# Projections as three float16 passes of high and low halves, and modulation gates made in the first body, in a fused adaLN attention and expert kernel

## What was changed

Tiles 9 to 31 are projected with float16 halves. The weights are split once into `w16` (high half by ScalarE in start step 2, low half by GpSimd behind the start stage); `hTA` is split in each body by VectorE into `h16` (`split_h`), and TensorE makes three passes, high times high, high times low of the weights, and low times high. `wqkv` now lies in the space of `AT`. The six VectorE operations on the gates leave the start stage and are spread over the first body as `mod_gates(0)` to `mod_gates(4)`; `gates` moves from ahead of body 2 to ahead of body 3, and SyncE reloads tiles ahead of the store of the modulation.

```diff
--- before.py
+++ after.py
@@ -78,7 +78,8 @@
         modB = sb("modB", [P, B, 2, D])
         idn = sb("idn", [P, P])
         idn16 = sb("idn16", [P, P], F16)
-        wqkv = sb("wqkv", [P, KD, 3 * D])
+        w16 = sb("w16", [P, 2, KD, 3 * D], F16)
+        h16 = sb("h16", [P, 2, KD, P], F16)
         qkvb = sb("qkvb", [P, 3 * D])
         wog = sb("wog", [P, B, KD, D])
         gob = sb("gob", [P, B, D])
@@ -129,6 +130,8 @@
             V16 = sb("V16", [P, 2, len(G16), H, 2, HV], F16)
 
 
+
+        wqkv = AT[:, 0, 0:6, :].rearrange("p s d -> p (s d)").rearrange("p (k n) -> p k n", k=KD)
         wm = EX[:, 0:3, :].rearrange("p a n -> p (a n)").rearrange("p (k n) -> p k n", k=KD)
         mod = AT[0:B, 1, 0:4, :].rearrange("b s d -> b (s d)")
         sgn = AT[0:B, 1, 4:6, :]
@@ -167,6 +170,10 @@
         a_xn = sem("a_xn")
         a_hT_ps = sem("a_hT_ps")
         a_hT = sem("a_hT")
+        h_hi = sem("h_hi")
+        h_lo = sem("h_lo")
+        w_hi = sem("w_hi")
+        w_lo = sem("w_lo")
         a_qk_ps = sem("a_qk_ps")
         a_v_ps = sem("a_v_ps")
         a_qk = sem("a_qk")
@@ -279,7 +286,7 @@
             sp.dma_start(ct[:], cT.rearrange("(k p) b -> p k b", p=P)).then_inc(s_ct, 16)
             sp.dma_start(wm[:, :, 0:2 * D], wm_v[:, :, 0:2 * D]).then_inc(s_modw[0], 16)
             sp.dma_start(idn[:], ident).then_inc(s_w, 16)
-            sp.dma_start(wqkv[:], qkv_wT.rearrange("(k p) n -> p k n", p=P)).then_inc(s_w, 16)
+            sp.dma_start(wqkv, qkv_wT.rearrange("(k p) n -> p k n", p=P)).then_inc(s_w, 16)
             sp.dma_start(xA[:, 1, :], x_v[:, 1, :]).then_inc(s_xA[1], 16)
             sp.dma_start(qkvb[:], qkv_b.rearrange("(a n) -> a n", a=1).to_broadcast([P, 3 * D])).then_inc(s_w, 16)
             sp.dma_start(rp[:], rope).then_inc(s_w, 16)
@@ -295,6 +302,8 @@
                     sp.dma_start(xA[:, t % 2, :], x_v[:, t + 2, :]).then_inc(s_xA[t % 2], 16)
 
             for t in range(5):
+                reload(t)
+            for t in range(5, TPB + 2):
                 reload(t)
             sp.wait_ge(mod_ready, 6)
             sp.dma_start(mod_dram[:, 2 * D:6 * D], mod).then_inc(s_modb, 16)
@@ -304,8 +313,6 @@
             sp.dma_start(modB[:], m6[:, :, SB:CB + 1, :].to_broadcast([P, B, 2, D])).then_inc(s_modb, 16)
             for u in range(2):
                 sp.dma_start(xC[:, u, :], x_v[:, u, :]).then_inc(s_xC[u], 16)
-            for t in range(5, TPB + 2):
-                reload(t)
 
             x1_v = x1_dram.rearrange("(g p) d -> p g d", p=P)
             h2_v = h2_dram.rearrange("(g p) d -> p g d", p=P)
@@ -385,6 +392,9 @@
                                          scale=SCALE).then_inc(b_exp, 1)
             for w in STEPS_A:
                 start(w)
+                if w.s == 2:
+                    act.wait_ge(s_w, 16 * 5)
+                    nc.scalar.copy(w16[:, 0, :, :], wqkv).then_inc(w_hi, 1)
             for w in ALL:
                 body(w)
 
@@ -469,6 +479,8 @@
             spread(1)
             for w in STEPS_A:
                 start(w)
+            pool.wait_ge(w_hi, 1)
+            nc.gpsimd.tensor_tensor(w16[:, 1, :, :], wqkv, w16[:, 0, :, :], ALU.subtract).then_inc(w_lo, 1)
             for w in ALL:
                 body(w)
 
@@ -481,18 +493,21 @@
                 for n in range(2):
                     ins = nc.vector.tensor_copy(mod[:, n * 512:(n + 1) * 512], mod_bank(n))
                 ins.then_inc(mod_ready, 1)
-                dve.wait_ge(mod_ready, 1)
+
+            def mod_gates(k):
+
+                dve.wait_ge(mod_ready, k + 1)
                 m4 = mod.rearrange("b (s d) -> b s d", s=4)
-                nc.vector.tensor_scalar(sgn, m4[:, 0::3, :], 0.0, 2.0, ALU.is_ge, ALU.mult).then_inc(mod_ready, 1)
-                nc.vector.tensor_scalar(m4[:, CB - GA, :], m4[:, CB - GA, :], 1.0, None, ALU.add)
-                dve.wait_ge(mod_ready, 2)
-                nc.vector.tensor_scalar(sgn, sgn, -1.0, None, ALU.add).then_inc(mod_ready, 1)
-                dve.wait_ge(mod_ready, 3)
-                nc.vector.tensor_tensor(m4[:, 0::3, :], m4[:, 0::3, :], sgn, ALU.mult).then_inc(mod_ready, 1)
-                dve.wait_ge(mod_ready, 4)
-                nc.vector.tensor_scalar(m4[:, 0::3, :], m4[:, 0::3, :], 0.25, None, ALU.max).then_inc(mod_ready, 1)
-                dve.wait_ge(mod_ready, 5)
-                nc.vector.tensor_tensor(m4[:, 0::3, :], m4[:, 0::3, :], sgn, ALU.mult).then_inc(mod_ready, 1)
+                if k == 0:
+                    ins = nc.vector.tensor_scalar(sgn, m4[:, 0::3, :], 0.0, 2.0, ALU.is_ge, ALU.mult)
+                elif k == 1:
+                    nc.vector.tensor_scalar(m4[:, CB - GA, :], m4[:, CB - GA, :], 1.0, None, ALU.add)
+                    ins = nc.vector.tensor_scalar(sgn, sgn, -1.0, None, ALU.add)
+                elif k == 3:
+                    ins = nc.vector.tensor_scalar(m4[:, 0::3, :], m4[:, 0::3, :], 0.25, None, ALU.max)
+                else:
+                    ins = nc.vector.tensor_tensor(m4[:, 0::3, :], m4[:, 0::3, :], sgn, ALU.mult)
+                ins.then_inc(mod_ready, 1)
 
             def gates():
 
@@ -561,6 +576,14 @@
                 after(dve, a_hT_ps, t)
                 nc.vector.tensor_scalar(xnA[:], xA[:, t % 2, :], mvA[:, t % 2, 0:1], rsA[:, t % 2:t % 2 + 1],
                                         ALU.subtract, ALU.mult).then_inc(a_xn, 1)
+
+            def split_h(t):
+
+                dve.wait_ge(a_hT, t + 1)
+                after(dve, a_qk_ps, t)
+                nc.vector.tensor_copy(h16[:, 0, :, :], hTA[:]).then_inc(h_hi, 1)
+                dve.wait_ge(h_hi, t - TPB)
+                nc.vector.tensor_tensor(h16[:, 1, :, :], hTA[:], h16[:, 0, :, :], ALU.subtract).then_inc(h_lo, 1)
 
             def add_v(t):
                 dve.wait_ge(a_v_ps, t + 1)
@@ -629,8 +652,11 @@
                         ins = nc.vector.tensor_scalar(hTA[:, k, :], psM[0][:, k * P:(k + 1) * P], modT[:, 1, k, bat:bat + 1],
                                                       modT[:, 0, k, bat:bat + 1], ALU.mult, ALU.add)
                     ins.then_inc(a_hT, 1)
+                    split_h(w.proj)
                 if turn is not None:
                     turned(turn, 0)
+                if w.b == 0:
+                    mod_gates(0)
                 if o is not None:
                     dve.wait_ge(b_pv, max(done[GROUPS * o + g] for g in range(GROUPS)))
                     after(dve, o_ps, o - 1)
@@ -638,6 +664,8 @@
                 split_group(0)
                 if w.proj is not None:
                     add_v(w.proj)
+                if w.b == 0:
+                    mod_gates(1)
                 split_group(1)
                 if c is not None:
                     dve.wait_ge(c_at_ps, c + 1)
@@ -657,8 +685,13 @@
                 split_group(2)
                 if w.rope is not None:
                     squares(w.rope)
+                if w.b == 0:
+                    mod_gates(2)
                 if w.proj is not None:
                     add_qk(w.proj)
+                if w.b == 0:
+                    mod_gates(3)
+                    mod_gates(4)
                 split_group(3)
                 if c is not None:
                     dve.wait_ge(c_proj, c + 1)
@@ -717,7 +750,7 @@
                 ins = nc.vector.memset(psO[n][:], 0.0)
             ins.then_inc(o_zero, 1)
             for w in ALL:
-                if w.b == 2:
+                if w.b == 3:
                     gates()
                 body(w)
 
@@ -815,15 +848,33 @@
                     mm = nc.tensor.transpose(out[:, k * P:(k + 1) * P], xnA[:, k * P:(k + 1) * P], idn[:])
                 mm.then_inc(a_hT_ps, 1)
 
+
+            PASSES = ((0, 0), (0, 1), (1, 0))
+
+            def split_project(bank, lo, hi, t):
+                for a, b in PASSES:
+                    if a == 1:
+                        pe.wait_ge(h_lo, t - TPB)
+                    for k in range(KD):
+                        mm = nc.tensor.matmul(bank, h16[:, a, k, :], w16[:, b, k, lo:hi],
+                                              start=(k == 0 and a + b == 0), stop=(k == KD - 1 and a == 1))
+                return mm
+
             def project_v(t):
-                pe.wait_ge(a_hT, t + 1)
+                if t <= TPB:
+                    pe.wait_ge(a_hT, t + 1)
                 if t <= TPB:
                     after(pe, a_v, t - 1)
                 else:
                     bank(0, a_v, t + 1)
-                for k in range(KD):
+                    pe.wait_ge(h_hi, t - TPB)
+                    if t == TPB + 1:
+                        pe.wait_ge(w_lo, 1)
+                for k in range(KD if t <= TPB else 0):
                     mm = nc.tensor.matmul(v_bank(t), hTA[:, k, :], wqkv[:, k, 2 * D:3 * D],
                                           start=(k == 0), stop=(k == KD - 1))
+                if t > TPB:
+                    mm = split_project(v_bank(t), 2 * D, 3 * D, t)
                 mm.then_inc(a_v_ps, 1)
 
```

(4 more changed lines are left out.)

## What the kernel has to compute

```python
x = L0_attn_tokens                                  # 4 x 1024 x 256
mod = (_silu(L0_c) @ L0_wmod).reshape(L0_c.shape[0], 6, 1, -1)
sa, ca, ga, sb, cb, gb = (mod[:, 0], mod[:, 1], mod[:, 2], mod[:, 3], mod[:, 4], mod[:, 5])
ga = (2 * (ga >= 0) - 1) * jnp.maximum(jnp.abs(ga), 0.25)
gb = (2 * (gb >= 0) - 1) * jnp.maximum(jnp.abs(gb), 0.25)
h = _layernorm(x, axis=-1) * (1 + ca) + sa
x = x + ga * _L0_attn_ref(h, L0_attn_qkv_w, L0_attn_qkv_b, L0_attn_out_w, L0_attn_out_b)
h = _layernorm(x, axis=-1) * (1 + cb) + sb
x = x + gb * _L0_ffn_ref(h, L0_ffn_gate_w, L0_ffn_w1, L0_ffn_w2, L0_ffn_w3)
```

## The kernel as it stood

| | before |
|---|---|
| median time | 1530.9 us |
| profiled execution | 1532.69 us, span 1530.9 us |
| TensorE busy (share of span) | 1325.0 us (87%) |
| VectorE busy | 1000.0 us (65%) |
| ScalarE busy | 989.5 us (65%) |
| GpSimd busy | 631.4 us (41%) |
| 300 to 320 us: TensorE, VectorE, ScalarE, GpSimd busy | 19.69, 12.86, 15.46, 14.43 us, clock 1.00 |
| 80 to 100 us: TensorE, VectorE, ScalarE, GpSimd busy | 7.66, 12.46, 10.87, 11.68 us, clock 0.71 |

### Its profile

One profiled execution on the slowest core, in us unless ns is written; L12 is line 12 of the kernel. 1 busy time (PEld: TensorE's weight loads), 2 busy tenths in 40 slices (PEclk: granted clock), 3 DMA queues, 4 the chain that ended last, 5 costly groups with the idle time before them and its releaser, 6 DMA issues. The chain is left out here.

```text
span 1530.9 us, 32046 instructions
## 1 busy us (share of the span) xinstructions
PE 1325.0 (87%) x12328; PEld 882.7 (58%) x12328; DVE 1000.0 (65%) x1776; ACT 989.5 (65%) x1143; POOL 631.4 (41%) x657
## 2 busy tenths in 40 slices
PE   5668999999999999999513999999999999999940
PEld 2423344444444443334313888888888888888830
DVE  5856566666666664222385787777777877877738
ACT  2566887777787778998013667666666666676632
POOL 3644567777777773111324123223222233232124
PEclk9779999999999999999555999999999999999975
DMA  3100000000000000000246456657667566567436
GB/s 109 64 7 8 8 22 22 25 29 29 28 27 29 25 22 22 22 25 23 64 135 220 161 219 235 245 195 248 229 211 252 209 227 253 192 241 238 132 127 223
DMA packets 108950, 183.80 MB, mean 120 GB/s; under 512 B 7732, under 2 KB 82484, under 8 KB 108856
## 3 DMA queue, kind: packets, MB, share of 16 engines
q1 hardware_dynamic: 101368, 162.05, 30.6%
q0 software_dynamic: 7488, 20.46, 4.2%
HBM read 159.66 MB, written 22.82 MB: 119 GB/s over the span
## 5 line engine op out<-in xcount | busy, mean ns | idle before, releaser
L384 ACT ACTIVATE EX<-psS 128x1024 f32<-128x1024 f32 x512 | 502.3, 1025 | 124.7 <-PE psS L763 121.1
L1437 PE MATMUL psG<-xh,wh 128*128 128x256 f16 x1248 | 342.3, 274 | 3.4 <-issue 2.0
L1437 PE MATMUL psG<-xh,wl 128*128 128x256 f16 x1248 | 342.3, 274 | 0.0
L1437 PE MATMUL psG<-xl,wh 128*128 128x256 f16 x1248 | 342.3, 274 | 0.0
L791 PE MATMUL psO<-EX,V 128*17 128x256 f32 x4096 | 273.5, 385 | 0.0
L1318 DVE SCALAR_TENSOR_TENSOR wl<-wf,wh 128x2048 f16<-128x2048 f32 x117 | 266.8, 2281 | 0.0
L1110 ACT ACTIVATE wh<-wf 128x2048 f16<-128x2048 f32 x117 | 223.6, 1912 | 0.0
L1131 ACT ACTIVATE sg<-psG 128x512 f32<-128x512 f32 x156 | 93.2, 597 | 177.2 <-PE psG L1437 177.2
L763 PE MATMUL psS<-QT,KT 64*128 64x512 f16 x1024 | 195.0, 390 | 12.9 <-ACT EX L384 5.9
L1172 POOL TENSOR_TENSOR gate<-cnt 128x1 f32<-128x1 f32 x39 | 9.5, 244 | 408.8 <-DVE come L1359 399.4
L1421 PE MATMUL psY<-wh,hh 128*128 128x256 f16 x624 | 170.9, 274 | 2.3 <-issue 2.3
(11 more groups left out here) (195 smaller groups left out, 1897.2 us busy)
## 6 DMA issues: line engine op xcount, KB each, us to landing
wf<-w SPq DMA_DIRECT2D x117, 1024.0 KB, 8.3
wf<-ys_dram SPq DMA_DIRECT2D x16, 512.0 KB, 5.9
xA<-x SPq DMA_DIRECT2D x32, 128.0 KB, 2.1
xC<-x SPq DMA_DIRECT2D x32, 128.0 KB, 2.3
x_dram<-x SPq DMA_DIRECT2D x32, 128.0 KB, 1.7
h_dram<-h SPq DMA_DIRECT2D x32, 128.0 KB, 1.7
X<-x_dram SPq DMA_DIRECT2D x1, 4096.0 KB, 15.0
y<-X SPq DMA_DIRECT2D x8, 512.0 KB, 3.1
```

The costliest lines, as they stand in the source:

```text
L384: nc.scalar.activation(EX[:, n % EXN, :], psS[n % 2][:].rearrange("p h q -> p (h q)"), ACT.Exp, scale=SCALE).then_inc(b_exp, 1)
L1437: mm = nc.tensor.matmul(psG[p % 2][:, g, n, :], (wh, wl)[a][:, u, n, k * F + f * P:k * F + (f + 1) * P], (xh, xl)[b][:, u, k, :], start=(k ...
```

## On the chip

About level: a run takes 0.47% more time than it did.

The kernel after takes 1536.8 us (median; 1535.98 to 1537.53) against 1529.3 us of the kernel before, measured beside it on the same chip: a ratio of 1.0047, with an interval of 1.0034 to 1.006. It is slower by 7.5 us, where 23.5 us less had been forecast. The profiled executions differ by 4.5 us (spans 1535.4 and 1530.9 us).

The account below looks back on a forecast made before the run. The prediction took TensorE to bound the attention bodies: 21 us from the projections plus 4.5 us at the start, less 1 us for the weight conversion and 1 us for VectorE's operations, gives 23.5 us, thus 1507.5 us, range 1501 to 1517.

Parts of the forecast that it names:

- TensorE sets the pace: Attention bodies: TensorE, busy 19.69 us of a 20 us window at full clock, hardly waits, so its savings lie on the path.
- the term of 21 us: Attention bodies: 0.92 us less TensorE time for each of the 23 tiles 9 to 31, 21 us in all.
- The float16 passes save 0.92 us a tile on TensorE: Projections in the attention bodies: V, Q and K take 1.96 us a tile as float16 in place of 2.88 us.
- VectorE's two operations take 0.4 us each and mostly fit in front of V: Each body, between hTA's end at 308.7 us and V's start at 309.7 us: 1 us lost over all tiles.
- The start gives 4.5 us less 1 us: Start stage: moving the gates gives about 4.5 us back; ScalarE's conversion of the weights takes up to 1 us again.
- The clock stays at full speed: Attention bodies: TensorE was read at full clock in the window from 300 us; the sum holds no clock loss.
- The rival that the prediction named: 23 bodies: longer VectorE chain makes TensorE wait 1.2 us each, 28 us, gain gone, 1534 us; slower given chance 0.03.

## Afterwards

### Why the prediction was wrong

The kernel after took 1536.8 us beside 1529.3 us of the kernel before, where 1507.5 us had been forecast. The main cause: two paths set the length of a body, and they were almost equally long. One is TensorE's own work. The other is a ring, a chain of waits over three engines that starts in one body and ends where the next can begin. It runs from the V projection to TensorE's transposes beside the next scores, VectorE's copies and row sums, GpSimd's inverse norm (5.44 us), VectorE's low halves of Q and K and its copy of K, TensorE's last transposes of the tile, and the next body. The saving of the Q and K projections isn't on the ring, and the change made the one TensorE slot that is on it, V, end 0.36 us later. With GpSimd's inverse norm computed for 8 of 32 columns, the kernel after fell from 1536.8 to 1519.2 us; with VectorE's split of `hTA` (the two operations that make its float16 halves) left out as well, to 1503.2 us. With the split alone left out it came to 1524.0 us.

1. *TensorE sets the pace, since it is busy 19.69 of 20 us at full clock, so all that it saves lies on the path.* The second half of this step failed, and with it the term of 21 us. TensorE did set the pace of the full bodies: with GpSimd's inverse norm shortened in the kernel before, they stayed at 20.37 us. But beside it stood a second path of almost the same length, on which the inverse norm ended 0.15 us ahead of its reader, and in bodies 1, 3 and 4 that path was the longer one already (19.44 us, 18.7 us with the inverse short). Leaving the split of `hTA` out of the kernel after, with all of TensorE's waits for it, saved 0.56 us a body (20.62 to 20.06 us) and not the 1.2 us by which a body missed the forecast (20.62 for 19.44 us), and TensorE then waited 0.77 us in each body for the copy of K, at the end of the ring.

2. *The float16 passes save 0.92 us a tile on TensorE.* Nearly right in size: 0.81 us where neither the split nor the full inverse stands in their way (body of 20.36 to 19.55 us). Q and K gave 0.51 us as forecast, V 0.30 us where 0.41 us had been counted. But the Q and K slot runs while GpSimd computes the inverse (316.07 to 317.38 us inside 315.93 to 321.37 us in the kernel after), so that its 0.51 us ended as waiting: for the copy of K alone TensorE waited 0.69 us, before 0.29 us.

3. *VectorE's two operations take 0.4 us each and mostly fit in front of V.* This step failed, and it turned a saving into a loss. They took 1.04 and 0.94 us. In the first body, with GpSimd idle, the same two took 0.29 and 0.43 us; with a single column in each half, beside GpSimd's work, still 0.94 and 0.77 us. By these numbers they are held up by GpSimd's rope operations on SBUF: those of one column end 0.03 us behind one of them. TensorE's V slot then ended 0.36 us later in the body instead of 0.41 us earlier, the row sums and the inverse moved with it, and a body took 20.62 us for 20.36 us. The forecast had put 1 us at this for all tiles together.
   The Trainium skill, "SBUF — State Buffer", section "Who interferes with whom", says that VectorE and GpSimd have one pair of ports in common, taken for a whole instruction by whichever issues first, and that a VectorE instruction with two SBUF inputs, or one in a mode with two ports, needs that pair and is blocked meanwhile. By that rule, the wait does not shrink with the operands of the blocked instruction, and the trace agrees: one column still took 0.94 us.

4. *The start gives 4.5 us less 1 us.* This term failed by the part that it left out. The gates did come off the path: with them and the reloads moved and the projections left in float32, the first exponential stood 3.9 us earlier (1528.2 us in all, beside 1531.1 us), and the first body grew no longer. In the full change the start won 1.4 us only. The stage still ran 4.2 us ahead behind ScalarE's conversion (1.47 us); what had been left out of the sum was GpSimd's low half of the weights (3.54 us), beside which VectorE's low halves of Q and K took 4.88 us in place of 2.00 us, with TensorE waiting. It looks like the hold-up of point 3; no run left this one operation out.

5. *The clock stays at full speed, a term put at nothing.* In body 5 a wait of 1.8 us of TensorE was followed by 4 us at a mean clock of 0.57, and the body took 21.48 us for 19.76 us. With the split cut to one column the same wait stood in body 5, the clock stayed at 1.00, and the body took 19.36 us; so most of this loss came with the clock, and the wait does not bring it every time. Body 23 took 21.36 us for 19.79 us, with a mean clock of 0.83 in the 10 us from 570 us and again from 590 us, where before it was 1.00 in the first of them. With the inverse short, body 23 took 18.26 us with float16 and with float32 projections alike. How much of its loss is the ring and how much the clock was not isolated.

The rival that the prediction named, TensorE waiting 1.2 us in each body for the longer VectorE chain, at 1534 us, came close: a body took 20.62 us where the forecast makes it 19.44 us (20.36 less 0.92 us), 1.18 us more. What it left out was GpSimd, both as the one that stretches the chain and as the one through which the delay goes on.

The sum by the two traces: 1.4 us won at the start and 0.8 us in bodies 0 to 4, 3.9 us lost in bodies 7 to 21, 2.3 us in bodies 5 and 6, and 1.6 us in bodies 22 to 24: 5.6 us lost up to the last exponential. The expert stage was 1.1 us shorter, which makes the 4.5 us between the two spans. The two medians differ by 7.5 us: the profiled execution of the kernel before (1532.7 us) was 3.4 us slower than its median, that of the kernel after 0.5 us slower. Where an execution of the same kernel gains or loses such 3 us was not followed up.

### What to carry to other kernels

A stretch in which one engine is busy 98% may have a second path of the same length: before counting a saving there, follow one period through all engines and note by how little each wait is missed, above all where a long operation of an idle-looking engine (here 5.44 us) ends just before its reader. A saving counts in full only if it lies on every one of these paths; one that runs beside the long operation is worth nothing as long as that operation ends last. Price new VectorE operations between SBUF tensors by an operation of the same kind that has GpSimd at work beside it in the trace. To set one-time GpSimd work, such as the conversion of the weights, where no VectorE operation on the path stands beside it follows from the same rows, but was not tried here.

### What the runs showed of the hardware

- A VectorE cast of 128x256 from SBUF to SBUF took 0.29 us with GpSimd idle and 1.04 us beside its tensor operations; with 128x2 elements it still took 0.94 us, ending 0.03 us behind the GpSimd operation. The subtraction with both inputs in SBUF took 0.43 us, 0.94 us and 0.77 us in the same three cases.
- GpSimd's power operation took 5.44 us for 128x32 elements and 1.65 us for 128x8: by an estimate from these two, 0.16 us a column and 0.4 us besides.
- Six float16 matmuls of 256 columns held TensorE for 0.76 us between scores, 0.11 us more than six times the pitch read in the expert stage; six of 512 columns held it for 1.31 us, as read.
- Of TensorE's waits of 1.8 us in stretches at 2.4 GHz some were followed by the lower clock and some not: in the kernel after, the one that ended at 200.56 us was followed by 4 us at a mean of 0.57 of that clock, the one that ended at 134.18 us by 4 us at 1.00; with the split cut to one column, the same wait in body 5 was followed by 4 us at 1.00.
